# Two edge stages of a graph network: gathers written out, and tile numbers loaded per pair

### What does this kernel compute?

```
edge_input = concat([x[src], x[dst], edge_features], -1)        # layer 0
h = relu(edge_input @ W1 + b1)
aggregated = segment_sum(h @ W2 + b2, dst)
x = layernorm(x + x + (relu(concat([x, aggregated], -1) @ W3 + b3) @ W4 + b4))

h_all = einsum('nf,rof->rno', x, W)                             # layer 1, 8 edge types, 8 heads
scores = leaky_relu(<h_all[type, src], attn_src> + <h_all[type, dst], attn_dst>)
w = exp(scores - amax[dst]); w = w / segment_sum(w, dst)[dst]
x = layernorm(x + segment_sum(h_all[type, src] * w, dst))
```

### What does the change do?

In the first stage the loop over iterations on GpSimd becomes a Python loop, so that all 352 gathers are written out. They read their indices from `src_ix` directly; the copy to `ixr`, the wait for it, and the wait for earlier gathers before it are gone. The waits for the ring's buffers stay.

In the second stage `load_tiles` loads one tile number per pair, 8 instead of 16, on both engines; TensorE forms one table address per pair of steps. On VectorE the load moves from the group's start to behind the first chunk of messages.

```diff
-                    def gather(it):
-                        for half in range(2):
-                            js = range(half * GR, (half + 1) * GR)
-                            if half == 0:
-                                pool.wait_ge(prepared, it + 1)
-                            for j in js:
-                                if not isinstance(it, int):
-                                    pool.wait_ge(g_in[j % GR], (it * 2 - 1 + half) * 16)
-                            pool.sem_inc(gate, 1)
-                            pool.tensor_copy(ixr[:, js.start:js.stop], m.src_ix[:, bass.ds(it * U + js.start, GR)]).then_inc(ix_copied, 1)
-                            pool.wait_ge(ix_copied, it * 2 + half + 1)
-                            for j in js:
-                                if j % 2 == 0:
-                                    pool.sem_inc(gate, 1)
-                                    wait_rows(pool, h_split, h_whole, it, j // 2, ago=GR // 2)
-                                    pool.sem_inc(gate, 1)
-                                pool.indirect_dma_start(G[:, j % GR, :], None, A_dram,
-                                                        bass.IndirectOffsetOnAxis(ap=ixr[:, j:j + 1], axis=0)
-                                                        ).then_inc(g_in[j % GR], 16)
-                    gather(0)
-                    with pool.Fori(1, ITERS) as it:
-                        gather(it)
+                    for it in range(ITERS):
+                        pool.wait_ge(prepared, it + 1)
+                        for j in range(U):
+                            t = it * U + j
+                            if j % 2 == 0:
+                                pool.sem_inc(gate, 1)
+                                wait_rows(pool, h_split, h_whole, it, j // 2, ago=GR // 2)
+                                pool.sem_inc(gate, 1)
+                            pool.indirect_dma_start(G[:, j % GR, :], None, A_dram,
+                                                    bass.IndirectOffsetOnAxis(ap=m.src_ix[:, t:t + 1], axis=0)
+                                                    ).then_inc(g_in[j % GR], 16)
...
             def load_tiles(eng, regs, gi):
-                eng.load(regs, m.nt_i[0:1, bass.ds(gi * GU, GU)])
+                eng.load(regs, m.nt_i[0:1, :].rearrange("o (k two) -> o k two", two=2)[:, bass.ds(gi * (GU // 2), GU // 2), 0])
...
-                    regs = [dve.alloc_register(f"nt_w{j}") for j in range(GU)]
+                    regs = [dve.alloc_register(f"nt_w{j}") for j in range(GU // 2)]
...
-                            nt = dve.snap(regs[j], min_val=0, max_val=NT - 1)
+                            nt = dve.snap(regs[j // 2], min_val=0, max_val=NT - 1)
...
-                        if prev:
-                            load_tiles(dve, regs, n - 1)
                         for j in range(GU):
                             if prev and j == 0:
                                 largest_weight()
                                 messages(0)
+                                load_tiles(dve, regs, n - 1)
...
-                    regs = [pe.alloc_register(f"nt_q{j}") for j in range(GU)]
+                    regs = [pe.alloc_register(f"nt_q{j}") for j in range(GU // 2)]
...
+                            nt = pe.snap(regs[k], min_val=0, max_val=NT - 1)
+                            tab = m.sdt[:, bass.ds(nt, 1), :, :].rearrange("p o k n -> p (o k) n")
                             for j in range(2 * k, 2 * k + 2):
-                                nt = pe.snap(regs[j], min_val=0, max_val=NT - 1)
-                                tab = m.sdt[:, bass.ds(nt, 1), :, :].rearrange("p o k n -> p (o k) n")
```

More of the change, by code:

```diff
@@ L552, in gnn_kernel @@
             G = sb(ctx, "G0", [P, GR, HID])
-            ixr = sb(ctx, "ixr0", [P, U], U32)
             ep = sb(ctx, "ep", [P, 2, CE * P], F32R)
@@ L564, in gnn_kernel @@
             e_high, e_split = sem(ctx, "e_high"), sem(ctx, "e_split")
-            (ix_copied, gate, prepared, prep, away_made, oh_made, turned, ohT_made, z_made, z_summed, h_high, h_split, h_whole, p_made, p_added) = (
-                sem(ctx, n) for n in ("ix_copied", "gate", "prepared", "prep", "away_made", "oh_made", "turned", "ohT_made", "z_made",
+            (gate, prepared, prep, away_made, oh_made, turned, ohT_made, z_made, z_summed, h_high, h_split, h_whole, p_made, p_added) = (
+                sem(ctx, n) for n in ("gate", "prepared", "prep", "away_made", "oh_made", "turned", "ohT_made", "z_made",
                                       "z_summed", "h_high", "h_split", "h_whole", "p_made", "p_added"))
```

### What does the profiler show before the change?

One profiled execution on the slowest core, in us unless ns is written; L12 is line 12 of the kernel. 1 busy time (PEld: TensorE's weight loads), 2 busy tenths in 40 slices (PEclk: granted clock), 3 DMA queues, 4 the chain that ended last, 5 costly groups with the idle time before them and its releaser, 6 DMA issues. The chain is left out here.

```text
span 1596.4 us, 30343 instructions
## 1 busy us (share of the span) xinstructions
PE 1403.2 (88%) x7286; PEld 968.9 (61%) x7287; DVE 1125.9 (71%) x2052; ACT 870.1 (55%) x2145; POOL 785.1 (49%) x787
## 2 busy tenths in 40 slices
PE   6979999999999999968999999976888899888871
PEld 2446777676776767743566688854555555555551
DVE  5359999999999999874344422224777778787767
ACT  1367777777777777740222122236666666666522
POOL 1146666666666666730000100017777777777723
PEclk9989999999999999988999999986999999999986
DMA  4347676767666676757000034433333333333551
GB/s 151 106 138 194 192 194 192 191 197 186 201 189 198 190 198 187 183 148 262 1 1 1 0 137 138 155 129 106 105 105 102 105 105 100 103 104 104 98 47 64
DMA packets 156730, 211.76 MB, mean 133 GB/s; under 512 B 65476, under 2 KB 116872, under 8 KB 156168
## 3 DMA queue, kind: packets, MB, share of 16 engines
q0 software_dynamic: 45056, 139.90, 32.5%
q1 hardware_dynamic: 108216, 64.97, 14.1%
q10 hardware_dynamic: 3408, 6.29, 1.1%
HBM read 181.66 MB, written 29.43 MB: 132 GB/s over the span
## 5 line engine op out<-in xcount | busy, mean ns | idle before, releaser
L640 POOL DMA_INDIRECT G<-A_table,ixr x352 | 391.9, 1113 | 202.1 <-DVE hb L682 95.5
L1228 POOL DMA_INDIRECT G<-L_table,tab_ix x352 | 350.0, 994 | 262.4 <-SPq L1219 153.9
L1495 PE MATMUL pw<-G,ohf 128*128 128x264 f32 x704 | 232.0, 427 | 34.0 <-DVE G L1261 33.7
L778 PE MATMUL pz<-w1e,ep 128*128 128x512 f32 x704 | 234.4, 414 | 8.6 <-DVE G L674 7.5
L674 DVE TENSOR_TENSOR G<-pz,G 128x1024 f32<-128x1024 f32 x176 | 214.9, 1221 | 29.7 <-PE pz L780 14.2
L780 PE MATMUL pz<-B,ohT 128*128 x704 | 219.2, 393 | 0.0
L792 PE MATMUL pp<-hb,oh 128*128 128x512 f32 x616 | 175.0, 406 | 32.7 <-DVE hb L682 32.7
L682 DVE SCALAR_TENSOR_TENSOR hb<-G,hb 128x1024 fp32r<-128x1024 f32 x154 | 188.0, 1221 | 2.0
L1495 PEld LDWEIGHTS pw<-G,ohf 128*128 128x128 f32 x704 | 116.3, 196 | 91.1 <-DVE G L1261 44.2
L737 ACT ACTIVATE hb<-G 128x1024 fp32r<-128x1024 f32 x154 | 161.1, 1046 | 3.4 <-DVE G L674 3.4
L792 PEld LDWEIGHTS pp<-hb,oh 128*128 128x128 f32 x616 | 110.6, 189 | 82.1 <-DVE hb L682 41.1
(11 more groups left out here) (215 smaller groups left out, 2152.2 us busy)
## 6 DMA issues: line engine op xcount, KB each, us to landing
ef<-in_efT SPq DMA_DIRECT2D x178, 128.0 KB, 3.3
L_table<-row SPq DMA_DIRECT2D x20, 1056.0 KB, 4.6
G<-A_table,ixr POOLq DMA_INDIRECT x352, 4.0
G<-L_table,tab_ix POOLq DMA_INDIRECT x352, 2.8
A_table<-Ab ACTq DMA_DIRECT2D x20, 256.0 KB, 2.0
meta_b<-in_meta SPq DMA_DIRECT2D x184, 4.0 KB
xTs<-in_xT SPq DMA_DIRECT2D x1, 2560.0 KB, 10.4
xs<-in_x SPq DMA_DIRECT2D x1, 2560.0 KB, 19.3
```

The source lines that it names most:

```text
L640: pool.indirect_dma_start(G[:, j % GR, :], None, A_dram, bass.IndirectOffsetOnAxis(ap=ixr[:, j:j + 1], axis=0)).then_inc(g_in[j % GR], 16)
L778: mm(z, ep[:, j // CE % 2, j % CE * P:(j % CE + 1) * P], m.w1e[:, w, :], start=(w == 0), stop=False)
L1228: pool.indirect_dma_start(G[:, n % 2, j, :], None, T_dram, bass.IndirectOffsetOnAxis(ap=m.tab_ix[:, t:t + 1], axis=0)).then_inc(g_in[n % 2 ...
L1495: last = mm(pw[:, j // 2 % 2, 0:ROW], ohf[:, 1 - b, j, :], G[:, 1 - b, j, :], start=(j % 2 == 0), stop=(j % 2 == 1))
```

### How long did it take before?

| | us |
|---|---|
| median of 3 runs | 1598.55 (1596.52 to 1600.09) |
| profiled execution | 1598.16 |
| its span in the trace | 1596.4 |
| first stage, 150 to 680 us: PE / DVE / ACT / POOL busy of 530 | 497.7 / 494.9 / 412.7 / 354.8 |
| second stage, 1000 to 1480 us: PE / DVE / ACT / POOL busy of 480 | 416.2 / 325.3 / 277.5 / 311.6 |

### Did it help?

New time over old: 1.0032, so close to no change.

| | before | after |
|---|---|---|
| median | 1596.47 us of 14 runs (1594.75 to 1600.09) | 1601.43 us of 14 runs (1596.92 to 1606.34) |
| profiled execution / its span | 1598.16 / 1596.4 us | 1601.09 / 1599.3 us |
| group of the second stage, mean of 15 | 20.74 us | 21.13 us |
| first stage, 150 to 680 us: VectorE waits for a gather / for TensorE | 12.7 / 5.3 us | 2.9 / 12.9 us |

The ratio after to before is 1.0032, with a 95% interval of 1.0022 to 1.0042: slower by about 5 us. The group's time is the distance between the starts of VectorE's capped weights: (1505.17 - 1188.27) / 15 us after, (1503.68 - 1192.51) / 15 us before. Fifteen groups at 0.38 us more are 5.7 us. In these two executions the fifteen groups began 4.2 us earlier after the change, so only part of it shows in the spans.

What follows compares the result with a forecast made beforehand. VectorE and TensorE together were taken to bound the first edge stage, a serial hand-over to start each second-stage group. The sum 1598.5 - 2 - 4.1 - 2 + 1 gave about 1591.5 us, range 1584.5 to 1598.5.

Steps and rivals of the forecast that it cites:

- The loads run under the first messages: Second stage, VectorE: loads moved behind the first messages run under their 0.6 us; 9 of 22 groups gain, 4.1 us.
- 1 us in all for a late second chunk: Second stage: the later second chunk of messages takes back about 1 us of the gain.
- 0.96 us where ScalarE releases it, and 0.46 us more for the loads and the branch: VectorE's idle time ahead of capped weights: 0.96 us, but 1.42 us every second group; extra 0.46 us is loads plus branch.
- Half as many numbers and addresses on TensorE give 2 us: Second stage, between small score products: a quarter of VectorE's 0.33 us wait per group goes, 2 us over 22 groups.
- The written-out gathers give 2 us: First stage: only the late gathers' excess wait goes, since TensorE's tile ends the same wait; 2 us off.
- The way to the other side: Second stage: loads outlast first messages on VectorE, 0.4 us lost in 22 groups, 8.8 us, about 1603 us; slower: chance 0.10.

### Why was the prediction wrong?

The forecast was 7.0 us less than before; the change cost 5 us (1601.43 against 1596.47 us). The main cause of the slowdown: the eight tile numbers of a group of the second stage, which lie two apart, took 1.84 us to load into registers on VectorE and 1.93 us on TensorE, where sixteen neighbouring ones had taken 1.10 and 1.11 us, and both loads stood on the path of the group. Put back to sixteen neighbours in the same places, the loss was gone (ratio to the kernel before 0.9996, 0.9982 to 1.0011, against 1.0032, 1.0022 to 1.0042, with the gaps). With half of the second stage's gathers left out of both kernels, so that the gathers set neither, the gaps cost 31.3 us (1589.04 against 1557.75 us).

- **"The loads run under the first messages": the step that failed.** The prediction took 4.1 us off for moving VectorE's load behind the first chunk of messages, whose 0.6 us was to cover it. It counted the numbers and not the way they lie, and so never priced the load. The load did start 0.1 us after that chunk and ran beside it, but it took 1.84 us against the chunk's 0.69 us. VectorE stood idle 1.2 to 1.3 us between the first and the second chunk in all 22 groups. The prediction's 1 us in all for a late second chunk was a fraction of this. TensorE, whose load of 1.11 us had been covered by its fill products, now stood 0.8 us in every group. Even sixteen neighbours, 1.10 us, left 0.56 us on VectorE.
- **"0.96 us where ScalarE releases it, and 0.46 us more for the loads and the branch": misread.** VectorE's idle time ahead of a group's capped weights was 0.96 us in one group and 1.42 us in the next, and the prediction put only the difference down to the loads and the branch. Both waits were mostly the load: without it VectorE waited 0.37 us for ScalarE's exponential in every group. In the group with 0.96 us the load ran from 1253.5 to about 1254.6 us, and the capped weights started at 1254.65 us; ScalarE's exponential had ended at 1254.03 us. Where the idle time was 1.42 us, the load took as long, but started 0.4 us instead of 0.1 us after the start of the subtraction ahead of it. The view of the waits names ScalarE as the releaser, because the register load has no row there. So the front of a group gained 0.82 us on average, where the forecast counted 0.46 us in 9 of 22 groups, and the hole behind the first chunk took it and more.
- **"Half as many numbers and addresses on TensorE give 2 us": the part on addresses was right in kind and too small, and not to be seen in the end time.** Half the numbers made the load longer. But with one table address per pair of steps the two runs of twelve small score products fell from 1.01 and 1.26 us to 0.51 us each, and VectorE's wait for them, 6.8 us in 15 groups, went. With half of the second stage's gathers left out, the kernel with sixteen neighbouring numbers had a group of 19.50 us, the kernel before one of 20.76 us. So the load's new place on VectorE and the single address on TensorE together shorten the group's chain by 1.26 us, and the gaps lengthen it by 1.57 us: +0.3 us a group, and +0.38 us was measured with all gathers. How the 1.26 us divide between the place and the address wasn't tried.
- **What the prediction didn't look at: the gathers of the second stage.** GpSimd needs 0.95 us for the shortest gather and 0.30 us to the next, 20.0 us for sixteen, and 20.6 to 21.1 us as they ran. With sixteen neighbours VectorE waited for them in each group and the 1.26 us stayed hidden: 1596.36 us, no faster than before. The Trainium skill, "Perfetto Trace Analysis", section "What 'DMA-bound' means", counts the issuing engine's sequencer among the limits when its track is solid DMA slices. The runs bear this out for the kernel with sixteen neighbours, whose group fell from 20.96 to 19.50 us when half of the gathers were left out; but the changed kernel's stream was as full, and its group stayed (21.13 to 21.07 us).
- **"The written-out gathers give 2 us": the mechanism was right, the gain in time did not show.** In the first stage VectorE's waits for gathers fell from 12.7 to 2.9 us, and its waits for TensorE at the same sum rose from 5.3 to 12.9 us, as foreseen; together they fell by 2.2 us. But the written-out gathers alone left the kernel's time at a ratio of 1.0003 (0.9990 to 1.0016). Where the 2.2 us went wasn't followed.
- **The way to the other side was the one that happened, but its number is in part luck.** It had the load outlast the first messages, with 0.4 us lost in each group and about 1603 us, and got a chance of 0.10; the group grew by 0.38 us and the time was 1601.43 us. Its 0.4 us stood for the stop on VectorE alone, which was 1.31 us; the 0.38 us are what remained after the front of the group and the score products had gained and TensorE had stopped too. And its sum left out the 3 us that the forecast's other terms were to win. The load of 1.10 us could be read from the view of its line before the change; the 1.84 us of the spaced load could not.

Open: why the kernel with both engines' loads put back to sixteen neighbours was slower than the one with VectorE's alone (1596.36 against 1592.96 us). In the first, VectorE's wait for a gather is about 0.6 us in some groups and 1.8 us in others, TensorE's granted clock was 0.97 over these groups against 1.00, and its gathers took 1.006 us against 0.985 us. Within a group the wait comes ahead of the clock: TensorE stood idle 1.77 us until 1300.99 us, waiting for the scores that waited for the gather, and from 1302.0 to 1304.9 us its granted clock was 0.50, the lower of the two levels (1.2 and 2.4 GHz); its products for two steps took 1.23 us there instead of 0.66 us. Another such wait, until 1237.70 us, was followed by a clock of 1.00. In the kernel with VectorE's load alone put back no wait for a gather is longer than 0.7 us in these groups, and no such product is slowed. What makes the gathers themselves longer wasn't tried. How the gaps' cost divides between the two engines isn't shown by putting back one load at a time either, since both of these kernels ran into the gathers; the sum of VectorE's 0.75 us and TensorE's 0.83 us only fits the 1.57 us.

### What carries over to other kernels?

A register load stands in an engine's stream like any instruction but shows only as idle time released by "issue" or by a neighbour: look up its own duration. Here it started 0.1 us after the instruction ahead of it and was covered for that instruction's length, no more: 1.84 us behind 0.69 us left 1.31 us. Fewer numbers were not a shorter load once they no longer lay side by side; load the whole stretch and use every second one, and check the new load's duration. And before shortening one chain, see which stream runs right beside it without a pause: an engine that is never idle for longer than its issue gap may set the group next, and halving its work tells whether it does: it shortened the group by 1.46 us in the kernel with sixteen neighbours and by nothing in the kernel before.

### What did the hardware show that was not expected?

- Eight 32-bit numbers two apart took 1.84 us (VectorE) and 1.93 us (TensorE) to load into registers; sixteen neighbours 1.10 us. The Trainium skill, "DMA: Bandwidth & Descriptors", section "Latency and other measured facts", gives a `tensor_load` a floor of about 0.6 us; both forms lie above it here.
- A gather on GpSimd that took 0.95 us at best took 0.985 to 1.016 us on average, depending on the kernel, with the same gathers and about 0.3 us between them. So the sum of sixteen met the group's time even in the changed kernel (21.13 us), whose group stayed at 21.07 us with half of the gathers: a full stream by itself was no proof of a limit.
